# Selective scan of a sequence block: states handled in pairs, and two weights moved into the buffer of the taps

**Trace summary.** One profiled execution on the slowest core, in us unless ns is written; L12 is line 12 of the kernel. 1 busy time (PEld: TensorE's weight loads), 2 busy tenths in 40 slices (PEclk: granted clock), 3 DMA queues, 4 the chain that ended last, 5 costly groups with the idle time before them and its releaser, 6 DMA issues. The chain is left out here.

```text
span 940.2 us, 11599 instructions
## 1 busy us (share of the span) xinstructions
PE 787.2 (84%) x3124; PEld 496.8 (53%) x3124; DVE 769.7 (82%) x1366; ACT 643.7 (68%) x1408; POOL 617.9 (66%) x558
## 2 busy tenths in 40 slices
PE   5588887887979888788788787677899999989978
PEld 2254554544545545355455554355566665558953
DVE  1289999999999999899999999994887776847723
ACT  4587878877878877778887787673666666735423
POOL 2289999999999999999999898995000000014300
PEclk9689999989999999899998899888999999999989
DMA  3558443532525416234254164200000000000000
GB/s 109 225 194 302 158 169 108 210 126 106 200 78 210 169 59 229 91 135 170 92 193 169 63 225 143 83 1 0 1 1 2 0 0 1 1 1 1 1 0 22
DMA packets 16082, 95.14 MB, mean 101 GB/s; under 512 B 3188, under 2 KB 5592, under 8 KB 7832
## 3 DMA queue, kind: packets, MB, share of 16 engines
q1 hardware_dynamic: 16024, 94.48, 28.1%
HBM read 93.30 MB, written 1.18 MB: 100 GB/s over the span
## 5 line engine op out<-in xcount | busy, mean ns | idle before, releaser
L1369 POOL TENSOR_TENSOR hc<-hs,bc 128x640 f32<-128x640 f32 (+1 forms) x256 | 377.1, 1473 | 18.0 <-DVE hs L1202 9.7
L1462 PE MATMUL psum<-hc,ident 128*128 128x320 f32 (+1 forms) x1024 | 323.4, 452 | 68.4 <-POOL hc L1369 67.8
L1462 PEld LDWEIGHTS psum<-hc,ident 128*128 128x128 f32 x1024 | 199.5, 203 | 179.3 <-POOL hc L1369 116.9
L1359 POOL TENSOR_TENSOR drive<-uu,bc 128x320 f32<-128x320 f32 x256 | 221.0, 863 | 23.7 <-DVE uu L1248 23.7
L1202 DVE TENSOR_TENSOR_SCAN hs<-psum,drive 128x320 f32<-128x320 f32 x256 | 208.1, 813 | 24.1 <-ACT psum L949 21.4
L1195 DVE TENSOR_TENSOR_SCAN hs<-drive,psum 128x320 f32<-128x320 f32 x256 | 205.1, 801 | 0.1
L949 ACT ACTIVATE psum<-dt,nega 128x320 f32<-128x320 f32 x256 | 134.0, 523 | 68.2 <-DVE hs L1202 66.3
L958 ACT ACTIVATE drive<-dt,nega 128x320 f32<-128x320 f32 x256 | 138.4, 547 | 0.0
L396 POOL COPY dt<-hs 128x256 f32<-128x256 f32 (+1 forms) x8 | 3.1, 397 | 183.9 <-DVE hc L365 171.4
L1212 DVE TENSOR_TENSOR psum<-psum,bc 128x320 f32<-128x320 f32 x256 | 122.0, 476 | 1.5
L1414 PE MATMUL psum<-hn,wtap 128*128 128x320 f32 x256 | 86.5, 466 | 19.4 <-DVE xi L1226 14.9
(11 more groups left out here) (148 smaller groups left out, 1156.4 us busy)
## 6 DMA issues: line engine op xcount, KB each, us to landing
bc<-x_scratch SPq DMA_DIRECT2D x64, 1280.0 KB, 6.4
wtap<-w_taps SPq DMA_DIRECT2D x4, 512.0 KB, 7.1
win<-w_in SPq DMA_DIRECT2D x4, 256.0 KB, 6.2
wq<-w_q SPq DMA_DIRECT2D x2, 512.0 KB, 8.6
wo<-w_o SPq DMA_DIRECT2D x2, 512.0 KB, 12.7
x_scratch<-xd SPq DMA_DIRECT2D x16, 40.0 KB, 1.5
h<-xT SPq DMA_DIRECT2D x1, 512.0 KB, 4.5
wout<-w_out SPq DMA_DIRECT2D x4, 128.0 KB, 6.2
```

Of the source, the lines that this page charges most:

```text
L1359: pool.tensor_tensor(dbu1[:, s % NBUF, :], uu1[:, n % 2, :], row(n, s, 1), ALU.mult)\
L1369: pool.tensor_tensor(hc[:, s % NBUF, :, lo:], hs[:, s % NBUF, :, lo:], c_s, ALU.mult).then_inc(S["hc_ready"], 1)
L1462: i = mm(bank(Y_BANK + hf, lo), ident[:, :], hc[:, s % NBUF, hf, lo:], start=False, stop=s == STATES - 1)
```

**Starting point.**

| | before |
|---|---|
| median of 3 runs | 943.84 us (943.47 to 946.81) |
| the profiled execution: time, span | 942.16 us, 940.2 us |
| VectorE busy | 769.7 us (82%) |
| GpSimd busy | 617.9 us (66%) |
| TensorE busy | 787.2 us (84%) |
| ScalarE busy | 643.7 us (68%) |
| mean granted TensorE clock | 0.947 |

**Reference program.**

```python
dA = jnp.exp(dt[..., None] * A)
dBu = dt[..., None] * Bm[:, :, None, :] * xi[..., None]

def step(h, t):
    da, dbu, c = t
    h = da * h + dbu
    return (h, jnp.einsum('bes,bs->be', h, c))
_, ys = jax.lax.scan(step, h0, (dA.transpose(1, 0, 2, 3), dBu.transpose(1, 0, 2, 3), Cm.transpose(1, 0, 2)))
y = ys.transpose(1, 0, 2) + xi * Dp
y = y * jax.nn.silu(z)
return jnp.einsum('bse,de->bsd', y, op_w)
```

**Modification.** Scan 0, the drives of both halves and the C product take two states in one instruction. In the joined scan the first decay of each state is a zero, set once by a memset, so that the second state does not go on from the first one's end; the decays are written from column 1 on. Scan 1 and the decays stay one per state. `hs` and `hc` get six places, and their axes change order. The drive of half 0 has one buffer of two states where it had two of one state. The places of the smaller operations among the states are laid anew on ScalarE, VectorE and TensorE, and on GpSimd the C product now comes ahead of the drive of two pairs later. The output projection goes to bank P_STAGE instead of R_STAGE. `wo2` and `wp` share the buffer `wtap` and are loaded once the last convolution is done.

```diff
+PAIR = 2
+SPAIRS = STATES // PAIR
+OUTS = 6
...
-        hs = sb("hs", [128, NBUF, HALVES, TOK])
-        hc = sb("hc", [128, NBUF, HALVES, TOK])
+        hs = sb("hs", [128, HALVES, OUTS, TOK])
+        hc = sb("hc", [128, HALVES, OUTS, TOK])
...
-        wo1, wo2 = (sb(n, [128, PAIRS, DIM]) for n in ("wo1", "wo2"))
-        wp = sb("wp", [DIM, 2 * FF])
+        wo1 = sb("wo1", [128, PAIRS, DIM])
+        wtapf = wtap[:, :, :, :].rearrange("p l a e -> p l (a e)")
+        wo2 = wtapf[:, 0, :].rearrange("p (c d) -> p c d", c=PAIRS)
+        wp = wtapf[:, 1, :]
...
+                if T == STEPS - 2:
+                    sp.wait_ge(S["convp_ready"], HALVES * STEPS)
+                    for dst, src in ((wo2, w_o2), (wp, w_p)):
+                        sp.dma_start(dst, src).then_inc(S["wload"], 16)
...
-                wait(act, S["scan0_done"], idx - NBUF + 1)
-                A(da0[:, s % NBUF, :], dt[:, T % 2, 0, :], ACT.Exp,
+                if s % PAIR == 0:
+                    wait(act, S["scan0_done"], (idx - NBUF) // PAIR + 1)
+                A(da0[:, s % NBUF, 1:], dt[:, T % 2, 0, 1:], ACT.Exp,
                   scale=nega[:, T // BATCH, s:s + 1]).then_inc(S["da0_ready"], 1)
...
+            V.memset(da0[:, :, 0:1], 0.0).then_inc(S["consts"], 1)
...
-            def scan0(T, s):
-                idx = STATES * T + s
-                V.wait_ge(S["da0_ready"], idx + 1)
-                V.wait_ge(S["dbu0_ready"], idx + 1)
-                wait(V, S["hc_ready"], idx - NBUF + 1)
-                V.tensor_tensor_scan(hs[:, s % NBUF, 0, :], da0[:, s % NBUF, :], d0(s),
+            def scan0(T, p):
+                g = SPAIRS * T + p
+                V.wait_ge(S["da0_ready"], PAIR * g + PAIR)
+                V.wait_ge(S["dbu0_ready"], g + 1)
+                wait(V, S["hc_ready"], g - OUTS // PAIR + 1)
+                V.tensor_tensor_scan(hs[:, 0, slot_of(T, p), :].rearrange("p s t -> p (s t)"),
+                                     da0[:, ring_of(p), :].rearrange("p s t -> p (s t)"), d0,
                                      0.0, ALU.mult, ALU.add).then_inc(S["scan0_done"], 1)
...
-                wait(V, S["scan0_done"], idx - 1)
-                V.tensor_tensor(d0(s), u0, row(n, s, 1), ALU.mult).then_inc(S["dbu0_ready"], 1)
+                wait(V, S["scan0_done"], g)
+                V.tensor_tensor(d0.rearrange("p (s t) -> p s t", s=PAIR),
+                                u0.rearrange("p (s t) -> p s t", s=1).broadcast_to([128, PAIR, TOK]),
+                                two_rows(n, p, 1), ALU.mult).then_inc(S["dbu0_ready"], 1)
...
-                wait(pool, S["scan1_done"], idx - NBUF + 1)
-                pool.tensor_tensor(dbu1[:, s % NBUF, :], uu1[:, n % 2, :], row(n, s, 1), ALU.mult)\
-                    .then_inc(S["dbu1_ready"], 1)
+                wait(pool, S["scan1_done"], PAIR * g - NBUF + PAIR)
+                pool.tensor_tensor(dbu1[:, ring_of(p), :],
+                                   uu1[:, n % 2, :].rearrange("p (s t) -> p s t", s=1).broadcast_to([128, PAIR, TOK]),
+                                   two_rows(n, p, 1), ALU.mult).then_inc(S["dbu1_ready"], 1)
...
+                pool.wait_ge(S["scan0_done"], g + 1)
+                pool.wait_ge(S["scan1_done"], PAIR * g + PAIR)
+                wait(pool, S["y_step"], g - OUTS // PAIR + 1)
+                c_s = two_rows(T, p, 0)[:, :, lo:].rearrange("p (o s) t -> p o s t", o=1)\
+                    .broadcast_to([128, HALVES, PAIR, TOK - lo])
+                pool.tensor_tensor(hc[:, :, slot_of(T, p), lo:], hs[:, :, slot_of(T, p), lo:], c_s, ALU.mult)\
+                    .then_inc(S["hc_ready"], 1)
...
-                for s in range(STATES):
-                    if s + 2 < STATES:
-                        dbu1_of(T, s + 2)
-                    elif live(T + 1):
-                        dbu1_of(T + 1, s + 2 - STATES)
-                    hc_of(T, s)
+                for p in range(SPAIRS):
+                    hc_of(T, p)
+                    if p + 2 < SPAIRS:
+                        dbu1_of(T, p + 2)
+                    elif live(T + 1):
+                        dbu1_of(T + 1, p + 2 - SPAIRS)
```

The order on VectorE for one pair, and the decays on ScalarE:

```diff
+                for p in range(SPAIRS):
+                    scan0(T, p)
+                    if p == SPAIRS - 1 and tail:
+                        u0_of(T + 1)
+                    scan1(T, PAIR * p)
+                    if p + 1 < SPAIRS:
+                        dbu0_of(T, p + 1)
+                    elif tail:
+                        dbu0_of(T + 1, 0)
...
+                    scan1(T, PAIR * p + 1)
...
                     if T or s:
                         da1_of(T, s)
-                    if s + 2 < STATES:
-                        da0_of(T, s + 2)
-                    elif s == STATES - 1 and tail:
-                        da0_of(T + 1, 0)
-                        da0_of(T + 1, 1)
+                    if s % PAIR == 0:
+                        for ahead in (s + 2, s + 3):
+                            if ahead < STATES:
+                                da0_of(T, ahead)
+                            elif tail:
+                                da0_of(T + 1, ahead - STATES)
```

More of the change, by code:

```diff
@@ L205, in bank, with two_rows, slot_of, ring_of @@
             return psum[:, b, lo:TOK]
[L207 to L217, removed]
+        def two_rows(n, p, which):
+            g = CHUNKS * n + PAIR * p // CHUNK
+            s = which * CHUNK + PAIR * p % CHUNK
+            return bc[:, g % RING, s:s + PAIR, :]
+        def slot_of(T, p):
+            s = (STATES * T + PAIR * p) % OUTS
+            return slice(s, s + PAIR)
+        def ring_of(p):
+            return slice(PAIR * p % NBUF, PAIR * p % NBUF + PAIR)
+        def chunk_wait(eng, n, p):
+            g = CHUNKS * n + PAIR * p // CHUNK
             eng.wait_ge(S["chunk%d" % (g % RING)], 16 * (g // RING) + 16)
@@ L892, in spread_rows @@
                 g = CHUNKS * n + c
-                wait(sp, S["hc_ready"], CHUNK * (g - RING + 1))
+                wait(sp, S["hc_ready"], CHUNK // PAIR * (g - RING + 1))
                 src = x_dram[n % 2:n % 2 + 1, 2 * CHUNK * c:2 * CHUNK * (c + 1), :].broadcast_to([128, 2 * CHUNK, TOK])
@@ L1022, in dt_poly @@
                 act.wait_ge(S["sqr_ready"], n + 1)
-                if n == 0:
+                if live(n + 1) and n:
+                    act.wait_ge(S["hn_ready"], n + 2)
+                else:
                     act.wait_ge(S["row_ready"], n + 1)
-                elif live(n - 2):
+                if live(n - 2):
                     act.wait_ge(S["h_ready"], BATCH + n - 1)
-                else:
-                    act.wait_ge(S["hn_ready"], n + 2)
                 A(bank2(P_STAGE), c3[:, :, :], ACT.Copy, bias=13.0 / 16).then_inc(S["q_ready"], 1)
@@ L1089, in last_step @@
                 if s == 15:
-                    norm_rstd(act, 0, 0, P_STAGE)
+                    norm_rstd(act, 0, 0, R_STAGE)
             square(0)
-            rstd_of(0)
+            norm_log(0)
+            norm_exp(0)
             square(1)
[L1095 to L1099, removed]
+            conv_gate(0, 0)
+            conv_gate(0, 1)
+            norm_log(1)
+            norm_exp(1)
             z_copy(0)
@@ L1107, in _ @@
             dt_mask(0)
+            conv_relu(1, 0)
             conv_exp(1, 0)
             dt_log(0)
+            conv_log(1, 0)
             conv_sigmoid(1, 0)
@@ L1132, in _ @@
                         z_copy(T + 1)
-                    if s == 2 and T:
-                        gate_sigmoid(T - 1)
                     if s == 2 and tail and (T + 1) % BATCH == 0:
                         diagonal((T + 1) // BATCH)
+                    if s == 2 and head:
+                        norm_log(T + 2)
                     if s == 3 and tail:
                         dt_abs(T + 1)
+                        dt_exp(T + 1)
                     if s == 4 and head:
-                        rstd_of(T + 2)
+                        norm_exp(T + 2)
                     if s == 5 and tail:
-                        dt_exp(T + 1)
-                    if s == 5:
-                        gate_relu(T)
+                        dt_square(T + 1)
+                        dt_mask(T + 1)
                     if s == 6 and tail:
-                        dt_square(T + 1)
+                        dt_poly(T + 1)
                     if s == 7 and tail:
[L1148 to L1151, removed]
+                        dt_log(T + 1)
+                    if s in (7, 11) and head:
+                        conv_relu(T + 2, s // 11)
+                        conv_exp(T + 2, s // 11)
+                    if s in (8, 13) and head:
+                        conv_log(T + 2, s // 13)
                     if s in (9, 13) and head:
                         conv_sigmoid(T + 2, s // 13)
-                    if s == 10 and tail:
-                        dt_log(T + 1)
+                    if s == 9 and tail:
+                        dt_relu(T + 1)
                     if s == 10:
```

(108 more changed lines are left out.)

85 lines of the change are left out of this document (30 added, 55 removed).

**After the run.** Faster: a run takes 0.83% less time than it did.

| | before | after |
|---|---|---|
| median | 943.65 us (940.64 to 946.81) | 935.84 us (934.37 to 937.07) |
| the profiled execution: time, span | 942.16 us, 940.2 us | 934.37 us, 932.6 us |
| GpSimd busy | 617.9 us | 583.7 us |
| VectorE busy | 769.7 us | 756.4 us |
| instructions | 11599 | 10834 |

The ratio after to before is 0.9917, with a 95% interval of 0.9898 to 0.9937: 7.8 us faster. The forecast was 921 us, and its range ended at 907 and 939 us, so the time lies inside, but the gain is a third of the 23 us that were named.

What follows compares the result with a forecast made beforehand. GpSimd was taken to set the time, with VectorE close under it. From 943.8 us, 35 us came off for paired GpSimd products and 12 us were added for new waits: 921 us, range 907 to 939 us.

Steps and rivals of the forecast that it cites:

- GpSimd was the limit, and a pair costs it 4.35 us instead of 4.62: GpSimd's drive and C products: it sets the time; joined products take 1.50 + 2.85 us a pair, 0.27 us less.
- 35 us come off where GpSimd sets the time: GpSimd's products in the scans: 0.27 us less a pair, 35 us over 128 pairs.
- VectorE falls to 4.1 to 4.25 us a pair, close under GpSimd: VectorE's first scan and drive: from 4.36 us a pair, joining drives saves at most 0.14 us, joining scans about as much.
- The starting value: VectorE before the change: 132.06 / 140 of GpSimd's 4.62 us, taken as 4.36 us a pair.
- 12 us for new waits: Charge against the gain, as engines wait for each other, ScalarE's work is bunched and results pass only after two states.
- ScalarE's bunched work: ScalarE refills the single decay bank between second-half scans, its other work now bunched between them; part of the 12 us.
- the coarser handing on: Between engines in the scans: a result is handed on only after two states; part of the 12 us.
- The strongest way to a slower kernel, 0.4 us of wait in each of 128 pairs: VectorE waits for ScalarE or GpSimd in every pair: 51 us lost, about 960 us; chance of slower 0.07.
- The transformer part stays: Part behind the scans: unchanged in time, its two late weight loads coming long before use.

**Why the direction was right and the gain a third of the forecast.**

The change made the kernel 7.8 us faster (ratio 0.9917, 0.9898 to 0.9937); 23 us had been forecast. The main cause of so small a gain is TensorE's clock. The sums reach TensorE in larger, rarer portions, it stands idle between them, the granted clock falls to 0.50 (1.2 GHz) in nearly every step, and what TensorE then makes late (the rows and z of the next step, or its convolution) holds up ScalarE's queue and through it VectorE's scan by about 2 us a step. With idle matmuls, whose results nobody reads, added at two places of a step, the clock stays at 1.00 in the middle steps; with nothing taken away, the kernel then took 917.7 us (ratio 0.9728, 0.9691 to 0.9765). With those of one place alone (933.1 us), steps of one execution with the same instructions took 35.66 us where the clock held and 37.34 us where it fell.

The kernel before lost clock too (a mean of 0.97 over steps 1 to 11, and 0.93 after), but there GpSimd filled the steps and mostly hid it. That the larger portions bring the difference, and not the new places of TensorE's smaller operations, is argued from the trace and not shown: no run changed one without the other. That 935.8 us lies within the stated range is owed to the range's width.

- **GpSimd was the limit, and a pair costs it 4.35 us instead of 4.62.** Right. GpSimd was busy for 37.27 of 37.43 us in a step before. The joined products took 1548 and 2903 ns, from start to start 1.51 and 2.85 us, so 4.36 us a pair; the slope is (2903 - 1548) / 640 = 2.12 ns an element, the one the forecast had drawn from the shorter products. The Trainium skill, "GPSIMD Engine Reference", section 3.1, states about 2.6 cycles an element for this operation, by its 1.2 GHz an estimate of 2.17 ns; the trace agrees within 3%. Per step GpSimd fell to 35.1 us.
- **35 us come off where GpSimd sets the time.** Right in kind, for the first three layers. In the last one GpSimd had been busy for only 32.98 of 36.25 us of a step and did not set the time; the forecast counted its pairs all the same. That step fell to 34.48 us, and with VectorE alone put back to one state an instruction it took 35.29 us, so 0.8 of the 1.8 us are VectorE's joined instructions; the rest is not attributed. What GpSimd's relief is worth where the clock holds is shown by steps 1 to 3 of two kernels with idle matmuls: 37.2 us a step with GpSimd at one state an instruction, 35.7 us in pairs, 1.5 us a step or 16 us over eleven steps. As wholes these kernels took 942.7 and 917.7 us, but in the later steps of the slower one the clock fell again. In the changed kernel, without the idle matmuls, GpSimd with one state an instruction took 947.3 us, 10 us more than in pairs.
- **VectorE falls to 4.1 to 4.25 us a pair, close under GpSimd.** Missed, on the low side. It was busy for 34.96 us a step, 4.37 us a pair, level with GpSimd's 35.1. The starting value was too low: 35.85 us a step is 4.48 us a pair, not 4.36, for the steps between 350 and 490 us lasted 36.7 to 40.8 us and not eight times 4.62. And the two joined operations saved 0.11 us of busy time a pair, where their durations alone give 0.28 (2 x 476 - 805 and 2 x 801 - 1467 ns): neighbours on VectorE overlap (a scan of 0.80 us from 300.13 on, the next instruction at 300.84). So without a wait, too, such a step takes 35 us.
- **12 us for new waits.** This term failed. The kernel kept 7.8 of the 35 us, so 27 us went, not 12. With the clock held by idle matmuls at two places it gained 26 us against the kernel before, so 9 us went, VectorE's higher floor and the last layer's pairs among them: 18 of the 27 us hang on the clock. ScalarE's bunched work and the coarser handing on were named, TensorE was not. VectorE waited 26.9 us for its decays in steps 1 to 11, which was 15.9 us before, when GpSimd was full anyway and the wait cost little; with the clock held it waited 7.6 us. The step that was skipped was to ask what larger portions do to TensorE. At the same place of a step TensorE before summed four records at a time with 0.97 us of idle time between, at clock 1.00; after, it stands idle for 2.28 us and then gets eight records, during which the clock falls.
- **The strongest way to a slower kernel, 0.4 us of wait in each of 128 pairs.** It did not come in this form: the 27 us are 0.2 us a pair, and VectorE's longer waits stood at one or two states of a step (2.18 us at state 2 in the step shown), not in every pair. With the clock held most middle steps had 0.7 us of wait in all.
- **The transformer part stays.** Right: from the start of the last scan to the end of the span 302.0 us before (940.2 - 638.2), 302.4 after (932.6 - 630.2). Single executions of kernels that differ in the scans alone had 304.0 to 305.9 us there, so it is not steadier than some us.

Two readings of the profile that looked sound did not hold. The wait at state 2 seemed to come from the sum that stands in the queue ahead of the rows; with that sum cut to 8 columns the kernel gained only 2 us, for the clock was low for longer (a mean of 0.89 in steps 1 to 11, and 0.93 with the whole sum), and in six of the eleven steps the wait stood at state 8, behind the convolution. And VectorE seemed the new limit; with its joined scan and drive undone most middle steps stayed at 37.5 us, and its idle time shrank (2.58 to 1.76 us) by what its work grew (34.96 to 35.75 us).

Open: which orders of the real work on TensorE would keep the clock up without idle matmuls was not tried, nor what the idle matmuls do to the kernel before as it stands, whose clock fell too. So the 18 us are shown as the clock's price in the changed kernel, not as its whole difference from the kernel before.

**What to carry to other kernels.**

When an engine that feeds TensorE is made to hand on less often, look at the granted clock per step, not only at busy time: here the bottleneck lost 2.2 us a step and the step kept its 37.4 us, because some 7 us of it ran at 1.2 GHz (a mean clock of 0.91 over 37.54 us) and the waits behind them took what was gained. A wait that names ScalarE may be TensorE's, two queues further back. Where steps of one kernel with the same instructions differ in length, put clock and waits of a short and a long one side by side before any experiment.

**What the runs showed of the hardware.**

- Adding work made the kernel faster. Twelve idle matmuls of 128 columns a step (24 records, 0.13 to 0.15 us each) took a middle step from 37.5 to 35.7 us.
- With part of TensorE's work taken away the clock was lower: the mean granted clock of the run was 0.91 with one of the eight sums of a step cut to 8 columns, 0.938 in the changed kernel, and 0.97 with idle matmuls at both places.
- The same idle time did not always go with a fall of the clock. Ahead of the skip product TensorE stood idle for about 1.1 us in all eleven middle steps of the kernel with idle matmuls at one place; in eight of them the clock fell there, in three it stayed at 1.00. In the kernel with both, a single idle time of 1.95 us passed at 1.00.
- A scan of 640 elements took 1467 ns against 801 ns for 320: about 2.1 ns an element and 135 ns for the instruction; joined, this and the drive saved 0.11 us of VectorE's busy time a pair.
